# A two-layer decoder on eight cores: window scores and causal products contracted over their own head group's 32 partitions

## The chip, the cores and the metric

One Trainium2 chip, all 8 cores, each running the same program. Cores 0 to 3 compute batch row 0 and cores 4 to 7 batch row 1, each the whole row; there is no communication between cores. The metric is the device time in microseconds (us) of the slowest core. TensorE is called PE, VectorE DVE, ScalarE ACT, GpSimd POOL and SyncE SP.

## The reference, cut to what matters

The input `x` is (2, 512, 128). Each of two layers adds self-attention, cross-attention to a context of 77 tokens and a feed-forward part to `x`, each on a layer-normed `x`. The change touches the two self-attentions.

Layer 0, 16 heads of width 8, four heads sharing one of four key/value groups, window of 32 keys:

```python
q = _apply_rotary(_rms_norm(q), cos, sin) * q_gain     # k likewise, no gain
k_full = jnp.repeat(k, rep, axis=1)
mask = (pos[:, None] >= pos[None, :]) & (pos[:, None] - pos[None, :] < WINDOW)
scores = jnp.einsum('bhqd,bhkd->bhqk', q, k_full) * scale
att = jax.nn.softmax(jnp.where(mask, scores, min), axis=-1)
y = jnp.einsum('bhqk,bhkd->bhqd', att, v_full)          # then pair_mix and Wo
```

Layer 1, 16 heads of width 8, causal and without a softmax:

```python
energy = jnp.einsum('bhnd,bhmd->bhnm', q, k) * jnp.tril(ones)   # q, k after silu and rotation
out = jnp.einsum('bhnm,bhmd->bhnd', energy, v)
out = norm(out * sigmoid(x @ Wg1 @ Wg2)) * ln_w + ln_b  # then Wo
```

## The kernel before, in words

The 512 tokens of a core are two halves `b` of T = 256 tokens. Everything of a half lives in its own tiles and its own four PSUM banks, `bank[b][0..3]`. Each engine has a program written out by hand at the end of its block: a list of calls in a fixed order, in which the two halves are interleaved. An engine takes its list strictly in that order, and each call starts with its waits on semaphores, so a call whose wait is not met holds up all that is listed behind it on its engine. There is no planner. All input DMAs are issued by SP at the start and both output DMAs at the end; the change issues, moves and removes none of them.

Features lie on the partitions as head * 8 + feature, so a group of four heads takes 32 partitions. Layer 0 runs so, for a half: DVE rotates q and k (`rotate`), ACT takes the root mean squares (`rms_heads`), DVE writes the keys `kT` and four copies `q_win[.., i, ..]` of the queries, each with only the partitions of head i of each group left nonzero (`normalise_heads`, L776 and L779). ACT's `split_window_keys` (L454) then writes four copies `k_win[b][:, g, :]` of the keys, in which all partitions but those of group g are multiplied by zero. PE's `window_scores(b, g)` puts the mask into bank g with an identity matmul (L1211) and adds eight matmuls (L1215), one for each 32 queries n, over all 128 partitions: 128 columns of queries (4 heads by 32) as weights, 64 keys moving. DVE takes the maxima of a bank (`window_maxima`, L786), PE subtracts them in PSUM (`window_shift`, L1221), ACT takes the exponential (`window_exp`, L459), PE transposes (L1228), ACT copies the probabilities (`window_probs`, L464), and PE forms the values (`window_values`, L1237), `tokens_first`, `features_first` and `window_output`. `cross_setup(0)` on PE and DVE prepares the cross-attention's keys; its DVE part writes `vx`, `kx_r`, adds a bias into `rows` (L831, semaphore `bv_added`) and writes `k_stack` (L836). It uses banks 2 and 3 of half 1, which is why `window_scores(1, 2)` and `(1, 3)` wait for it. `keep_warm` (L1150) issues bf16 matmuls of zeros whose results nobody reads.

Layer 1 works in chunks of 64 tokens. DVE rotates q and k (`rotate_both`), ACT writes four masked copies of the queries (`split_queries`, L538), and DVE's `split_keys` (L890) writes four masked copies `k_groups` of the keys. `linear_states` (L1397) forms the state of each chunk from keys and values (64 tokens as contraction, 128 columns), which DVE masks (`chunk_states`, L903) and POOL sums along the chunks. `linear_products(b, g)` (L1411) forms the products of one head group within the chunks into bank g: four matmuls over 128 partitions with 64 columns as weights and 256 moving; DVE multiplies by the causal mask (`causal`, L910). Banks 2 and 3 first hold the states, so groups 2 and 3 wait for `chunk_states`. `linear_values` (L1427, L1431) adds states and products into the outputs, then come the gate (`gate_outputs`), `transpose_gated`, the norm and `linear_output`.

An f32 matmul stands in the trace as two weight loads (PEld) and two matmul records (PE).

Of the kernel before, what the change touches and what calls it, by code (L numbers as in the profile page):

```python
# [23 lines left out]
ALU = mybir.AluOpType  # L24
ACT = mybir.ActivationFunctionType
# [5 lines left out]
NB = 2  # L31
S = 512
T = S // NB
NC = T // P
H, HD = 16, 8
KVH = 4
REP = H // KVH
WIN = 32
NQ = T // WIN
# [3 lines left out]
NG = H // GH  # L43
# [8 lines left out]
CH = 64  # L52
NCH = T // CH
# [23 lines left out]
KEYS = 2 * WIN  # L77
# [13 lines left out]
def decoder_kernel(nc, d, out):  # L91
    with ExitStack() as ctx:
# [9 lines left out]
        def sems(name):  # L102
            return [sem(f"{name}_{b}") for b in range(NB)]


        bank = [[ctx.enter_context(nc.psum_tensor(f"bank{b}{i}", [P, 512], F32)) for i in range(4)]
                for b in range(NB)]
# [6 lines left out]
        def w(key, name):  # L114
            tile, where = packs[key]
            lo, hi = where[name]
            return tile[:, lo:hi]

        ident = w("a", "ident")
# [25 lines left out]
        kT = [kT_row[:, T * b:T * b + WIN + T] for b in range(NB)]  # L145
# [10 lines left out]
        q_win = sbs("q_win", [P, NQ, REP, WIN])  # L156
# [22 lines left out]
        probs = sbs("probs", [P, NSTEP, T])  # L179


        k_win = [probs[b][:, 0:5, :].rearrange("p s t -> p (s t)")[:, 0:KVH * (WIN + T)]
                 .rearrange("p (g t) -> p g t", g=KVH) for b in range(NB)]


        hT = oT_raw
# [3 lines left out]
        q_heads = [probs[b][:, 4:4 + REP, :] for b in range(NB)]  # L190
        k_groups = [probs[b][:, 8:8 + NG, :] for b in range(NB)]
        v_tok = sbs("v_tok", [P, NC, P])
# [67 lines left out]

        lin_act, lin_dve, q_split, k_split, state_sum = (sems(n) for n in
            ("lin_act", "lin_dve", "q_split", "k_split", "state_sum"))
        STATE_SC = KVH
        SILU_ACT, GATE_ACT, KEYS_ACT, STATE_DVE, CAUSAL_DVE, GATED_DVE = 2, 3, 4, 2, 2 + NG, 4 + NG
# [21 lines left out]
        NOW = slice(WIN, WIN + T)  # L286
# [4 lines left out]
        def q_block(n, width):  # L291
            return slice(width * n, width * (n + 1))
# [117 lines left out]
        def _(act):  # L410
# [37 lines left out]

            def split_window_keys(b):

                act.wait_ge(k_done[0], 1)
                act.wait_ge(k_done[b], 1)
                for g in range(KVH):
                    act.activation(k_win[b][:, g, :], kT[b], ACT.Copy, scale=w("a", "of_group")[:, g:g + 1]  # L454
                                   ).then_inc(k_split[b], 1)

            def window_exp(b, g):
# [129 lines left out]
            square_heads(1)  # L587
            split_window_keys(0)
            window_exp(0, 0)
# [7 lines left out]
            rms_heads(1)  # L597
            split_window_keys(1)
            cross_keys(0)
# [107 lines left out]
        def _(dve):  # L707
# [177 lines left out]

            def split_keys(b):

                dve.wait_ge(k_done[b], 2)
                for g in range(NG):
                    dve.tensor_scalar(k_groups[b][:, g, :], kT[b][:, NOW], w("a", "of_group")[:, g:g + 1], None, ALU.mult  # L890
                                      ).then_inc(k_split[b], 1)

            def copy_values(b):
# [194 lines left out]
            gram_weights()  # L1088
            split_keys(0)
            copy_values(0)  # L1090
# [4 lines left out]
            copy_values(1)  # L1095
            split_keys(1)
            causal(0, 2)
# [47 lines left out]
        def _(pe):  # L1145
# [32 lines left out]
            def mean_squares(b):  # L1178
                pe.wait_ge(squares[b], 1)
                pe.matmul(bank[b][0][:, :], w("a", "head_mean"), squared[b][:, :, :].rearrange("p n t -> p (n t)"),  # L1180
                          start=True, stop=True).then_inc(ms_ps[b], 1)
# [18 lines left out]

            def window_scores(b, g):

                pe.wait_ge(pack_in["m"], 16)
                pe.wait_ge(r_done[b], 2)
                pe.wait_ge(v_done[b], 1)
                pe.wait_ge(rope_parts[b], 2)
                if b and g >= 2:
                    pe.wait_ge(vx_done[0], 1)
                    pe.wait_ge(kx_done[0], KX[0])
                    pe.wait_ge(bv_added, 1)  # L1210
                pe.matmul(bank[b][g][:, :], w("m", "ident"), w("m", "win_mask" if b else "win_mask0"), start=True, stop=True)  # L1211
                pe.wait_ge(k_split[b], g + 1)
                pe.wait_ge(q_done[b], REP)
                for n in range(NQ):
                    mm = pe.matmul(bank[b][g][:, KEYS * n:KEYS * (n + 1)], q_win[b][:, n, :, :].rearrange("p i q -> p (i q)"),  # L1215
                                   k_win[b][:, g, WIN * n:WIN * n + KEYS], start=False, stop=True, skip_group_check=True)
                mm.then_inc(sc_ps[b], 1)

# [181 lines left out]

            def linear_products(b, g):

                if g == 0:
                    pe.wait_ge(q_split[b], REP)
                pe.wait_ge(k_split[b], NG + g + 1)
                if g >= 2:
                    pe.wait_ge(lin_dve[b], g - 1)
                for pair in range(NC):
                    for half in range(2):
                        n = 2 * pair + half  # L1410
                        mm = pe.matmul(bank[b][g][64 * half:64 * half + 64, q_block(pair, REP * CH)],  # L1411
                                       k_groups[b][:, g, q_block(n, CH)], q_heads[b][:, :, q_block(n, CH)],
                                       start=True, stop=True)
                mm.then_inc(sc_ps[b], 1)

# [111 lines left out]
            project_windows(1)  # L1527
            window_scores(0, 0)
            window_scores(0, 1)
            window_scores(0, 2)  # L1530
            window_shift(0, 0)
            window_scores(0, 3)
            window_shift(0, 1)
            window_shift(0, 2)
            mean_squares(1)
            window_shift(0, 3)
# [5 lines left out]
            window_values(0)  # L1542
            window_scores(1, 0)
            tokens_first(0, 0)
            tokens_first(0, 1)
            window_scores(1, 1)
            features_first(0)
            window_scores(1, 2)
            window_output(0)
            window_scores(1, 3)  # L1550
            window_shift(1, 0)
# [70 lines left out]
            linear_states(0)  # L1622
            linear_products(0, 0)
            linear_products(0, 1)
            transpose_keys(1)
            linear_products(0, 2)
            linear_products(0, 3)
            linear_states(1)
            linear_products(1, 0)
            linear_values(0, 0)  # L1630
            linear_values(0, 1)
            linear_values(0, 2)
            linear_values(0, 3)
            linear_products(1, 1)
            transpose_gated(0)
            linear_products(1, 2)
            linear_products(1, 3)
            transpose_xn(0, LN_GATE)
# [175 lines left out]
```

## Time and profile before

| | |
|---|---|
| time, median of 3 runs | 171.87 us (171.44 to 175.17) |
| span of the profiled execution, slowest core (3) | 169.4 us; the eight cores 166.5 to 169.4 |
| mean granted TensorE clock of the cores | 0.958 to 0.980 of full |
| PE busy | 146.0 us (86%), 1316 matmul records |
| PE weight loads busy | 101.5 us (60%) |
| DVE busy | 94.8 us (56%) |
| ACT busy | 81.1 us (48%) |
| POOL busy | 19.7 us (12%) |

The profile is of one execution, on its slowest core. Its own time is the span of 169.4 us, from the first to the last instruction; the median of the runs is 2.5 us above it. Layer 0's self-attention takes about 10 to 57 us of it, layer 1's 92 to 127 us. Matmuls are pipelined and their ends are modelled, so PE busy overstates how full the array is: the distance between starts says more.

### The profile page before, as it was taken

To read this page: it belongs to the slowest core of one execution; us is meant where nothing else is said; L and a number is where in the kernel's file an instruction comes from. 1 tells how busy PE (TensorE), PEld (TensorE's weight loads), DVE (VectorE), ACT (ScalarE), POOL (GpSimd) and SP (SyncE) were. 2 spreads that over 40 slices of the span, in tenths; PEclk is the share of its full clock that TensorE was granted. 3 is DMA by queue.
4 is the path that set the end of the run, shared out by engine and by line. 5 is a ranking of instruction groups with operands and counts; after the bars stand their busy time and mean duration, and the time that the engine had idled before them with its cause. 6 is when DMAs were issued, how large, how long until landed. Compare 5 with 4: busy or idle time off the path is not lost.

```text
span 169.4 us, 3316 instructions; the slowest of 8 cores (166.5 to 169.4 us)
## 1 busy us (share of the span) xinstructions
PE 146.0 (86%) x1316; PEld 101.5 (60%) x1316; DVE 94.8 (56%) x274; ACT 81.1 (48%) x185; POOL 19.7 (12%) x51
## 2 busy tenths in 40 slices
PE   6369999979998799797888798898979999998852
PEld 2056897969877456454767575575754654456622
DVE  0064535396608927672425899916578971441692
ACT  3123704870476346576886775302252859553010
POOL 8300000000010050010010004710101000011030
PEclk9956999999999969999999999999999999999996
DMA  4898810000000000000000000000000000000002
GB/s 74 247 318 306 314 48 0 0 6 0 0 6 0 0 4 0 0 0 4 0 0 0 0 0 6 0 4 4 0 4 0 0 0 2 4 0 0 0 2 62
DMA packets 2737, 5.99 MB, mean 35 GB/s; under 512 B 464, under 2 KB 1633, under 8 KB 2594
## 3 DMA queue, kind: packets, MB, share of 16 engines
q1 hardware_dynamic: 2722, 5.78, 11.0%
q8 instruction: 10, 0.16, 0.4%
q14 instruction: 5, 0.04, 0.1%
HBM read 5.52 MB, written 0.26 MB: 34 GB/s over the span
## 4 chain that ended last, share of the span: by engine, by line
PE 56%; DVE 22%; ACT 12%; DMA 4%; issue 3%; SPq 1%; DVEq 0%
PE bank L1215 8%; PE bank L1160 7%; PE bank L1322 5%; DMA X<-in_x 4%; PE bank L1331 4%; PE bank L1341 4%; DVE shift L855 3%; PE bank L1431 3%; PE bank L1164 3%; PE bank L1487 2%; DVE stats L723 2%; PE bank L1300 2%; PE bank L1155 2%; ACT L412 2%; PE bank L1427 1%
## 5 line engine op out<-in xcount | busy, mean ns | idle before, releaser
L367 POOL TENSOR_TENSOR X<-X,rows 128x256 f32<-128x256 f32 x8 | 5.8, 725 | 115.2 <-DVE xn L731 93.0
L417 ACT ACTIVATE lnv<-mv,eps 128x2 f32<-128x2 f32 x14 | 4.1, 296 | 26.3 <-DVE mv L726 26.2
L1215 PEld LDWEIGHTS bank<-probs,q_win 128*128 128x128 f32 x128 | 15.3, 192 | 2.1 <-ACT probs L454 1.8
L1215 PE MATMUL bank<-probs,q_win 128*128 128x64 f32 x128 | 15.3, 273 | 1.3 <-DVE q_win L779 1.3
L855 DVE TENSOR_REDUCE shift<-bank 128x4 f32<-128x308 f32 x32 | 12.9, 468 | 1.5 <-PE bank L1300 1.5
L1322 PE MATMUL bank<-q_stack,k_stack 100*103 100x256 f32 (+1 forms) x48 | 11.9, 328 | 1.6 <-ACT q_stack L503 1.1
L1150 PE MATMUL bank<-zeros 128*128 128x512 bf16 x36 | 10.7, 449 | 1.3 <-POOL zeros L338 1.3
L846 DVE SCALAR_TENSOR_TENSOR q_stack<-bank,pack_b,q_stack 32x256 fp32r<-32x256 f32 x16 | 6.9, 472 | 8.8 <-ACT q_stack L496 8.7
L1322 PEld LDWEIGHTS bank<-q_stack,k_stack 100*103 100x103 f32 (+1 forms) x48 | 6.7, 167 | 7.9 <-ACT q_stack L503 2.8
L736 DVE TENSOR_TENSOR X<-X,bank 128x256 f32<-128x256 f32 x12 | 5.0, 421 | 11.0 <-PE bank L1164 9.1
L1155 PE MATMUL bank<-pack_a,xn 128*128 128x128 f32 x24 | 6.5, 332 | 5.0 <-DVE xn L731 4.9
L723 DVE BATCH_NORM_STATS2 stats<-X 128x6 f32<-128x128 f32 x24 | 5.8, 285 | 8.3 <-DMA X<-in_x 7.9
L786 DVE TENSOR_REDUCE shift_b<-bank 128x8 bf16<-128x512 f32 x8 | 5.5, 686 | 6.3 <-PE bank L1215 6.1
L1160 PE MATMUL bank<-xnT_row,pack_b 128*128 128x256 f32 x32 | 9.0, 423 | 0.0
L1341 PE MATMUL bank<-probs,pack_b 103*32 103x256 f32 (+1 forms) x96 | 8.9, 407 | 0.0
L1155 PEld LDWEIGHTS bank<-pack_a,xn 128*128 128x128 f32 x24 | 3.3, 147 | 9.3 <-issue 5.3
L509 ACT ACTIVATE probs<-bank,mask_col 103x512 f32<-103x512 f32 (+1 forms) x12 | 7.8, 686 | 1.9 <-PE bank L1322 1.9
L496 ACT ACTIVATE q_stack<-bank,pack_b 128x256 fp32r<-128x256 f32 x16 | 6.7, 483 | 4.0 <-PE bank L1160 3.9
L509 ACT ACTIVATE probs<-bank 103x512 f32<-103x512 f32 (+1 forms) x12 | 6.9, 596 | 3.0 <-PE bank L1322 2.8
L1331 PE MATMUL bank<-probs,vx 103*32 103x256 f32 (+1 forms) x96 | 8.3, 390 | 0.0
L459 ACT ACTIVATE win_exp<-bank 128x512 f32<-128x512 f32 x8 | 4.3, 600 | 7.7 <-PE bank L1221 7.7
L1411 PE MATMUL bank<-probs 128*64 128x256 f32 x64 | 8.0, 387 | 0.0
(204 smaller groups left out, 299.1 us busy)
## 6 DMA issues: line engine op xcount, KB each, us to landing
pack_b<-in_pack_b SPq DMA_DIRECT2D x1, 1272.5 KB, 11.8
pack_e<-in_pack_e SPq DMA_DIRECT2D x1, 782.0 KB, 13.5
pack_a<-in_pack_a SPq DMA_DIRECT2D x1, 709.5 KB, 9.1
pack_c<-in_pack_c SPq DMA_DIRECT2D x1, 514.0 KB, 9.9
pack_d<-in_pack_d SPq DMA_DIRECT2D x1, 481.0 KB, 11.6
pack_a<-in_pack_a SPq DMA_DIRECT2D x1, 400.0 KB, 6.1
pack_m<-in_pack_m SPq DMA_DIRECT2D x1, 328.0 KB, 9.8
w_up<-in_w_up SPq DMA_DIRECT2D x1, 260.0 KB
```

What stands on the lines that cost most here:

```text
L509: act.activation(probs[b][0:hi - lo, 2 * p:2 * p + 2, :], halves(bank[b][1 + p % 2])[0:hi - lo], ACT.Exp, bias=mask_col[0:hi - lo, p // 2: ...
L723: dve.bn_stats(stats[b][:, c, :], norm_source(b, ln)[:, c, :]).then_inc(stats_done[b], 1)
L846: dve.scalar_tensor_tensor(q_stack[b][low, g, :], bank[b][g][low, 0:T], w("b", f"bq{l}")[low, g:g + 1], q_stack[b][low, g, :].bitcast(F32) ...
L855: dve.tensor_reduce(shift[b][:, c, g, 0:GH], bank[b][g][:, 0:GK].rearrange("p (h k) -> p h k", k=S2), AX.X, ALU.max).then_inc(xa_max[b], 1)
L1150: pe.matmul(target[:, :], zeros[:, 0:P], zeros[:, :], start=True, stop=True)
L1155: mm = pe.transpose(bank[b][0][:, tok(c)], norm_target(b, ln, c), ident)
L1160: return pe.matmul(target, weights, xnT[b][:, NOW], start=True, stop=True)
L1215: mm = pe.matmul(bank[b][g][:, KEYS * n:KEYS * (n + 1)], q_win[b][:, n, :, :].rearrange("p i q -> p (i q)"), k_win[b][:, g, WIN * n:WIN * ...
L1322: mm = pe.matmul(halves(bank[b][1 + p % 2])[0:hi - lo, n, :], k_stack[l][0:STACK, g, :, :].rearrange("p h s -> p (h s)")[:, lo:hi], q_stac ...
L1331: pe.matmul(bank[b][3][WIN * g:WIN * (g + 1), 0:T], vx[l][0:hi - lo, r, g, :], probs[b][0:hi - lo, NG * r + g, :], start=(r == 0), stop=(r ...
L1341: mm = pe.matmul(bank[b][0][WIN * g:WIN * (g + 1), 0:T], w("b", "same_head")[0:hi - lo, WIN * r:WIN * (r + 1)], probs[b][0:hi - lo, NG * r ...
L1411: mm = pe.matmul(bank[b][g][64 * half:64 * half + 64, q_block(pair, REP * CH)], k_groups[b][:, g, q_block(n, CH)], q_heads[b][:, :, q_bloc ...
```

## The change

In layer 0, `window_scores` takes all four groups at once. For each n it issues four matmuls, group g reading only its own 32 partitions of `q_win` and of `kT` itself, into bank g. `split_window_keys`, `k_win` and their semaphore are gone. The four masks move to a call of their own, `window_masks(b)`, which for half 1 waits for `vx_done`, `kx_done` and `bv_added` ahead of the first mask. The banks' semaphore `sc_ps` is raised four times at the end, by the matmuls of the last n. In layer 1, `linear_products(b)` does the same with four chunks and four groups, from `kT` and `q_heads`; `split_keys` and `k_groups` are gone, and it waits for both `chunk_states` of its half at its head. PE's order changes as the last part shows.

```diff
@@ act
-            def split_window_keys(b):
-                act.wait_ge(k_done[0], 1)
-                act.wait_ge(k_done[b], 1)
-                for g in range(KVH):
-                    act.activation(k_win[b][:, g, :], kT[b], ACT.Copy, scale=w("a", "of_group")[:, g:g + 1]
-                                   ).then_inc(k_split[b], 1)
...
@@ dve
-            def split_keys(b):
-                dve.wait_ge(k_done[b], 2)
-                for g in range(NG):
-                    dve.tensor_scalar(k_groups[b][:, g, :], kT[b][:, NOW], w("a", "of_group")[:, g:g + 1], None, ALU.mult
-                                      ).then_inc(k_split[b], 1)
...
@@ pe
-            def window_scores(b, g):
+            def window_masks(b):
                 pe.wait_ge(pack_in["m"], 16)
                 pe.wait_ge(r_done[b], 2)
                 pe.wait_ge(v_done[b], 1)
                 pe.wait_ge(rope_parts[b], 2)
-                if b and g >= 2:
+                if b:
                     pe.wait_ge(vx_done[0], 1)
                     pe.wait_ge(kx_done[0], KX[0])
                     pe.wait_ge(bv_added, 1)
-                pe.matmul(bank[b][g][:, :], w("m", "ident"), w("m", "win_mask" if b else "win_mask0"), start=True, stop=True)
-                pe.wait_ge(k_split[b], g + 1)
+                for g in range(KVH):
+                    pe.matmul(bank[b][g][:, :], w("m", "ident"), w("m", "win_mask" if b else "win_mask0"),
+                              start=True, stop=True)
+
+            def window_scores(b):
+                pe.wait_ge(k_done[0], 1)
+                pe.wait_ge(k_done[b], 1)
                 pe.wait_ge(q_done[b], REP)
                 for n in range(NQ):
-                    mm = pe.matmul(bank[b][g][:, KEYS * n:KEYS * (n + 1)], q_win[b][:, n, :, :].rearrange("p i q -> p (i q)"),
-                                   k_win[b][:, g, WIN * n:WIN * n + KEYS], start=False, stop=True, skip_group_check=True)
-                mm.then_inc(sc_ps[b], 1)
+                    for g in range(KVH):
+                        group = slice(WIN * g, WIN * (g + 1))
+                        mm = pe.matmul(bank[b][g][:, KEYS * n:KEYS * (n + 1)],
+                                       q_win[b][group, n, :, :].rearrange("p i q -> p (i q)"),
+                                       kT[b][group, WIN * n:WIN * n + KEYS], start=False, stop=True, skip_group_check=True)
+                        if n == NQ - 1:
+                            mm.then_inc(sc_ps[b], 1)
...
-            def linear_products(b, g):
-                if g == 0:
-                    pe.wait_ge(q_split[b], REP)
-                pe.wait_ge(k_split[b], NG + g + 1)
-                if g >= 2:
-                    pe.wait_ge(lin_dve[b], g - 1)
-                for pair in range(NC):
-                    for half in range(2):
-                        n = 2 * pair + half
+            def linear_products(b):
+                pe.wait_ge(q_split[b], REP)
+                pe.wait_ge(k_done[b], 2)
+                pe.wait_ge(v_done[b], 2)
+                pe.wait_ge(lin_dve[b], STATE_DVE)
+                for n in range(NCH):
+                    pair, half = n // 2, n % 2
+                    for g in range(NG):
+                        group = slice(WIN * g, WIN * (g + 1))
                         mm = pe.matmul(bank[b][g][64 * half:64 * half + 64, q_block(pair, REP * CH)],
-                                       k_groups[b][:, g, q_block(n, CH)], q_heads[b][:, :, q_block(n, CH)],
+                                       kT[b][group, WIN + CH * n:WIN + CH * (n + 1)], q_heads[b][group, :, q_block(n, CH)],
                                        start=True, stop=True)
-                mm.then_inc(sc_ps[b], 1)
+                        if n == NCH - 1:
+                            mm.then_inc(sc_ps[b], 1)
...
@@ the order on pe, layer 0
-            window_scores(0, 0)
-            window_scores(0, 1)
-            window_scores(0, 2)
+            window_masks(0)
+            window_scores(0)
+            mean_squares(1)
             window_shift(0, 0)
-            window_scores(0, 3)
             window_shift(0, 1)
             window_shift(0, 2)
-            mean_squares(1)
             window_shift(0, 3)
...
-            window_scores(1, 0)
+            window_masks(1)
+            window_scores(1)
             tokens_first(0, 0)
             tokens_first(0, 1)
-            window_scores(1, 1)
             features_first(0)
-            window_scores(1, 2)
             window_output(0)
-            window_scores(1, 3)
...
@@ the order on pe, layer 1
             linear_states(0)
-            linear_products(0, 0)
-            linear_products(0, 1)
             transpose_keys(1)
-            linear_products(0, 2)
-            linear_products(0, 3)
+            linear_products(0)
             linear_states(1)
-            linear_products(1, 0)
+            linear_products(1)
             linear_values(0, 0)
             linear_values(0, 1)
             linear_values(0, 2)
             linear_values(0, 3)
-            linear_products(1, 1)
             transpose_gated(0)
-            linear_products(1, 2)
-            linear_products(1, 3)
             transpose_xn(0, LN_GATE)
```

## Rows read from the trace of the kernel before

**Rows 1.** Page of the kernel before: the chain that ended last, by engine

```profile
PE 56%; DVE 22%; ACT 12%; DMA 4%; issue 3%; SPq 1%; DVEq 0%
```

**Rows 2.** Page: costliest groups; busy us and mean ns, then idle and releaser

```profile
L1215 PEld LDWEIGHTS bank<-probs,q_win 128*128 128x128 f32 x128 | 15.3, 192 | 2.1 <-ACT probs L454 1.8
L1215 PE MATMUL bank<-probs,q_win 128*128 128x64 f32 x128 | 15.3, 273 | 1.3 <-DVE q_win L779 1.3
```

**Rows 3.** Timeline of PE, layer 0: start us, duration us, operation, [idle before]

```profile
20.00 1.97 PE L1215 MATMUL bank<-probs,q_win 128*128 128x64 f32 x16
...
32.87 1.16 PE L1237 MATMUL bank<-win_probs,v_win 64*32 64x128 f32 x64
...
35.61 1.97 PE L1215 MATMUL bank<-probs,q_win 128*128 128x64 f32 x16 [1.26 <-DVE q_win L779]
...
43.13 1.89 PE L1215 MATMUL bank<-probs,q_win 128*128 128x64 f32 x16
44.86 1.34 PE L1221 MATMUL bank<-shift_b,pack_m 128*128 128x512 bf16 x4
...
46.47 1.89 PE L1150 MATMUL bank<-zeros 128*128 128x512 bf16 x8
```

**Rows 4.** Timeline of ACT, layer 0

```profile
30.05 2.06 ACT L464 ACTIVATE win_probs<-bank 128x512 f32<-128x512 f32 x4
...
33.97 1.81 ACT L454 ACTIVATE probs<-kT_row,pack_a 128x288 f32<-128x288 f32 x4 [0.62 <-DVE kT_row L776]
```

**Rows 5.** Timeline of DVE, layer 0

```profile
28.06 0.69 DVE L786 TENSOR_REDUCE shift_b<-bank 128x8 bf16<-128x512 f32 x1 [1.47 <-PE bank L1215]
...
33.80 1.66 DVE L779 SCALAR_TENSOR_TENSOR q_win<-by_cos,gain_group,rms 128x256 f32<-128x256 f32 x4
...
37.08 0.29 DVE L831 TENSOR_TENSOR rows<-rows,bank 128x128 f32<-128x128 f32 x1
37.29 1.50 DVE L836 TENSOR_TENSOR k_stack<-kx_r,pack_b 128x616 fp32r<-128x616 f32 x2
...
39.69 1.44 DVE L786 TENSOR_REDUCE shift_b<-bank 128x8 bf16<-128x512 f32 x2
43.11 0.42 DVE L736 TENSOR_TENSOR X<-X,bank 128x256 f32<-128x256 f32 x1 [1.98 <-PE bank L1164]
...
44.26 1.50 DVE L786 TENSOR_REDUCE shift_b<-bank 128x8 bf16<-128x512 f32 x2
```

**Rows 6.** Windows, PE: stretch, length, busy (instructions), granted clock, DMA

```profile
32.00:36.00 4.00, 2.74 (x78) 1.00 0.02 4
...
56.00:60.00 4.00, 2.79 (x12) 1.00 0.00 0
60.00:64.00 4.00, 4.00 (x16) 0.57 0.01 4
```

**Rows 7.** Timeline of PE, layer 1

```profile
102.10 0.72 PE L1397 MATMUL bank<-v_tok,o_tok 64*128 64x128 f32 x8 [0.73 <-DVE v_tok L895]
102.75 1.95 PE L1411 MATMUL bank<-probs 128*64 128x256 f32 x16
...
108.10 1.08 PE L1411 MATMUL bank<-probs 128*64 128x256 f32 x8
109.11 0.65 PE L1431 MATMUL bank<-win_probs,win_exp 64*32 64x64 f32 x32
...
113.91 1.95 PE L1411 MATMUL bank<-probs 128*64 128x256 f32 x16
...
117.26 0.43 PE L1427 MATMUL bank<-qT,state 128*128 128x64 f32 x2 [0.27 <-DVE win_probs L910]
```

**Rows 8.** Timeline of DVE, layer 1

```profile
100.49 1.13 DVE L890 TENSOR_SCALAR probs<-kT_row,pack_a 128x256 f32<-128x256 f32 x4
...
108.44 0.61 DVE L903 TENSOR_TENSOR state<-bank,pack_d 128x256 f32<-128x256 f32 x2
...
116.53 0.68 DVE L910 TENSOR_TENSOR win_probs<-bank,pack_d 128x512 f32<-128x512 f32 x1
```

More of the change, by code:

```diff
@@ L179, in decoder_kernel @@
         probs = sbs("probs", [P, NSTEP, T])
-        k_win = [probs[b][:, 0:5, :].rearrange("p s t -> p (s t)")[:, 0:KVH * (WIN + T)]
-                 .rearrange("p (g t) -> p g t", g=KVH) for b in range(NB)]
         hT = oT_raw
@@ L190, in decoder_kernel @@
         q_heads = [probs[b][:, 4:4 + REP, :] for b in range(NB)]
-        k_groups = [probs[b][:, 8:8 + NG, :] for b in range(NB)]
         v_tok = sbs("v_tok", [P, NC, P])
@@ L259, in decoder_kernel @@
         gelu_done = sems("gelu_done")
-        lin_act, lin_dve, q_split, k_split, state_sum = (sems(n) for n in
-            ("lin_act", "lin_dve", "q_split", "k_split", "state_sum"))
+        lin_act, lin_dve, q_split, state_sum = (sems(n) for n in ("lin_act", "lin_dve", "q_split", "state_sum"))
         STATE_SC = KVH
@@ L587, in _ @@
             square_heads(1)
-            split_window_keys(0)
             window_exp(0, 0)
@@ L597, in _ @@
             rms_heads(1)
-            split_window_keys(1)
             cross_keys(0)
@@ L1088, in _ @@
             gram_weights()
-            split_keys(0)
             copy_values(0)
@@ L1095, in _ @@
             copy_values(1)
-            split_keys(1)
             causal(0, 2)
```

## The prediction

> **What bounds the kernel now.** I read the chain of waits by engine first: TensorE (PE) holds 56% of it, VectorE (DVE) 22%, ScalarE (ACT) 12% [rows 1]. PE leads, but not everywhere, so a saving on PE counts only where PE ends last. The costliest groups come next: the window scores (L1215) are 128 records of matmul and 128 of weight load, 15.3 us busy on either side [rows 2]. The reader should see that an f32 matmul leaves two records, and that the weight load of 128 columns sets the pace: in a row of 16 records of 1.97 us, the last record's own 0.27 us taken off, starts lie (1.97 - 0.27) / 15 = 0.11 us apart [rows 2, 3], though only 64 columns move. Eight such rows stand in layer 0, near 1.75 us each. The timeline by engine then shows the hand-overs, and the windows show the granted clock.
>
> **What row tiles cost.** The nearest rows to a tile of 32 partitions are tiles of 64. The states (L1397) load 128 columns from either half of the partitions; 8 records take 0.72 us [rows 7], (0.72 - 0.27) / 7 = 0.064 us apart with the first load in it, against 0.11 us for full height. So two row tiles of 128 columns do run abreast, loads too. The values of layer 0 (L1237), tiles of 64x32, give (1.16 - 0.27) / 63 = 0.014 us [rows 3], so starts can come much closer than I need. I take four abreast: 64 records of 0.11 / 4 = 0.0275 us, 1.75 us and 0.27 us of latency, 2.0 us for all four banks of a half. Bounds: two abreast, 3.7 us; none abreast, 64 x 0.11 + 0.2 = 7.2 us. For the causal products (L1411) 16 records take 1.95 us, (1.95 - 0.38) / 15 = 0.105 us apart [rows 7], two column tiles abreast. After, 32 records in eight tiles: 0.026 us each, 1.2 us a half; two row tiles abreast would make it 2.0 us, none 3.6 us.
>
> The Trainium skill (TensorE: Matmul & The Clock Gate, "Measured speedup vs the span model") puts four row tiles of 32 partitions at 3.07 times, not 4. By that rule one half's scores would take about 2.5 us and the two halves together 1.0 us more than in my sum. No row here shows four row tiles.
>
> **Layer 0, first half.** Before, the fourth bank of scores is done at 28.06, where its maximum starts [rows 5]. After, the masks (four, 0.22 us each, the spacing of (1.89 - 0.38) / 7 [rows 3]) run from about 19.6, the scores end near 22.5. What is late next is DVE: its maxima took 1.50 us for two [rows 5], so four need 3.0 us in a row, where before three of them hid under PE's scores. The last shift is in at 25.6 and the last exponential at 26.2, against 30.1 before, after which ACT's four copies of probabilities take 2.06 us [rows 4]. So the half is 3.9 us earlier, not 5. ACT's key copies of this half were ready while PE did other work: removed, they save nearly nothing by themselves.
>
> **Layer 0, second half.** ACT's root mean squares follow the copies, so `q_win` of half 1 moves with them: 33.80 [rows 5] becomes 29.9, done 31.5. ACT's four key copies (1.81 us from 33.97 [rows 4]) go; they delayed nothing that q_win did not (the scores waited for q_win at 35.61 [rows 3]), but `copy_outputs` of half 0 stood behind them. The new cost is a wait: `window_masks(1)` now waits at its head for `bv_added`, which came 37.37 - 35.46 = 1.9 us after q_win [rows 5]. Queued behind it on PE are all scores of half 1 and the whole output of half 0 (transposes, `window_output`). So masks start at 33.4, scores at 34.3, end 36.3; the token transposes (eight records 0.11 us apart, 0.9 us) end 37.2. DVE then normalises outputs (39.69 less the end of k_stack, 37.29 + 1.50: about 1 us [rows 5]), takes two maxima (1.5 us), adds to X and takes statistics (1.15 us, from 43.11 to the maxima at 44.26 [rows 5]) and two more maxima: 41.9. Before, the last maximum ended at 44.26 + 1.50 = 45.76 [rows 5]. Net for layer 0: 3.9 us. Of the 10.5 us that PE no longer works there, the rest becomes idle PE.
>
> **Layer 1.** DVE's split of keys goes, twice 1.13 us [rows 8]. But DVE now has to wait for the products of half 0, which start only behind the states of half 0 and the key transposes of half 1, and about 1.2 us of the 2.2 is lost there again: the last state (108.44 + 0.61 before [rows 8]) comes at 108.0. But `linear_products(1)` now waits for that state ahead of its first matmul (before only banks 2 and 3 did), and `linear_values(0, 0)` is queued behind it: 108.0 + 1.0 = 109.0 against 109.11 [rows 7]. Here the gain is 0.1 us. The products between the values of half 0 and the gate transpose go, 0.4 us on the path; the 1.95 us of products at 113.91 lay under DVE, whose last causal product at 116.53 [rows 8] still releases PE, which stood at 117.26 [rows 7]. Net 0.4 us.
>
> **Sum without the clock.** 3.9 + 0.4 = 4.3 us: the profiled span of 169.4 becomes 165.1. The median of the runs, 171.87, is 2.5 us above that span, and I carry the 2.5 over: 167.6.
>
> **The clock.** From 56 to 60 us PE was busy 2.79 of 4.00 us at a granted clock of 1.00; in the 4 us behind it the grant was 0.57 [rows 6], a mean between 2.4 and 1.2 GHz, which loses 4 x 0.43 = 1.7 us of PE's time. The change makes four emptier stretches than that one: (a) 30.4 (values of half 0 done, 3.6 us ahead of 32.87 + 1.16 [rows 3]) to 33.4, PE idle in front of the masks of half 1; (b) 37.2 to 41.9, where only two transposes, an output and four shifts are left while scores filled the stretch before (1.89 us from 43.13 was one of four [rows 3]); (c) 102.4 to 108.0, where products (1.95 us from 102.75, one of two such pairs [rows 7]) shrink to 1 us; (d) 113.2 to 116.9, where the 1.95 us of filler at 113.91 is gone. PE-bound work stands behind each: masks and scores; transposes and eight warming matmuls (L1150, 1.89 us [rows 3]), which at half clock only cost; products and values of half 0; values of half 1. A fall costs up to 1.7 us, less where DVE or ACT hides it. I count two full falls' worth over the four places: 3.4 us, with ends of 0 and 6.8. The forecast is 167.6 + 3.4 = 171.0 us, no change that can be told.
>
> The Trainium skill (same page, "What's actually happening") says that "the default state is throttled, and activity releases the throttle"; the rows of 56 to 64 us agree with it, and it speaks against a change that empties PE.
>
> **Rivals.** (1) The clock holds, or falls once where others hide it: 167.6, with one cheap fall 168.3. For it: the grant stayed 1.00 over 32 to 36 us and behind it, with PE busy 2.74 us of the 4 [rows 6], less than from 56 to 60. Against: the new stretches are longer and emptier. 0.24. (2) Row tiles run only two abreast: 1.7 us a half more in layer 0, 0.8 in products, partly replacing idle: 167.6 + 4.2 = 171.8, and with one fall 173.5. For it: only two are seen. Against: the 0.014 us spacing. 0.08. (3) The slower side: the falls come at all four places and each lasts through the PE-bound work behind it, 2 us or more apiece. Beyond 4.3 us in all the gain is gone; beyond 7.7 us, that is 1.9 us a place, the kernel is slower by over 2%: about 176. 0.12. (4) Row tiles do not overlap at all: scores of a half are done 5.2 us later than in my sum and DVE no longer works beneath them, so layer 0 gives up 2 x 5.2 us of my sum and the products of half 1 3.6 - 1.2 = 2.4 us: 167.6 + 12.8 = 180.4. 0.03.
>
> **Numbers.** My case, the gain mostly given back by the clock, has 0.53, its own range 168.8 to 174.2. A measurement here tells about 2%, 3.4 us, from no change: faster means below 168.4, slower above 175.3. Rival 1 and the edge of my case give faster 0.26; rivals 3 and 4 give slower 0.14; the rest, 0.60, is the same. The range runs from rival 1 (167.2, the bound of a slightly better second half) to four full falls, 167.6 + 6.8 = 174.4, and leaves rivals 3, 4 and some of 1 out.
>
> **What would show it.** Scores: two rows of 64 records near 2.0 us each, with 0.0275 us between starts; 0.055 would be rival 2, 0.11 rival 4. Products: two rows of 32 records of 1.2 us. The last maximum of half 1 at 41.9. PE waiting for L831 ahead of L1211 of half 1. A granted clock under 1.00 behind each of (a) to (d); if it stays at 1.00 there, I am wrong and rival 1 holds. If DVE's last causal product of half 1 comes much before 116, layer 1 was worth more than I say.

## The result, and the profile after

The changed kernel takes 182.19 us (median of 4 runs, 181.57 to 182.81), the kernel before 171.91 us beside it: a ratio of 1.057, interval 1.052 to 1.063. It is 10.3 us slower; I had forecast 171.0 us in a range up to 174.4. The profiled execution has a span of 179.8 us on its slowest core (6), against 169.4 before; its eight cores lie between 173.0 and 179.8 us. Where a number below comes from a disturbed execution (p1, d1 and c1, whose profiles have one die slower than the other), I use the profile only as a look at the clock, not as a comparison of times.

The page of the changed kernel, its busy share and its clock line (the span in 40 slices of 4.5 us, granted TensorE clock in tenths of full):

```profile
PE 147.5 (82%) x1316; PEld 98.9 (55%) x1316; DVE 92.7 (52%) x266; ACT 78.0 (43%) x177; POOL 19.4 (11%) x51
...
PE   7199984996997898978887937948997999998853
...
PEclk9858999555599969999999985555559999999995
```

The reader should see two runs of 5 in the last line that the kernel before does not have (its mean grant was 0.96 to 0.98 of full on all cores; here it is 0.84 to 0.90): one in slices 7 to 10, one in slices 24 to 29, counted from 0. All line numbers are those of the changed kernel now: scores L1198, masks L1187, products L1396, values L1413 and L1417, warming matmuls L1125, maxima L770.

The timeline of PE, changed kernel, core 6 (start us, duration us, operation, idle before it and what ended that):

```profile
19.30 2.01 PE L1198 MATMUL bank<-kT_row,q_win 32*128 32x64 f32 x64
...
31.86 1.87 PE L1187 MATMUL bank<-pack_m 128*128 128x512 bf16 x4 [2.77 <-DVE rows L815]
33.66 3.69 PE L1198 MATMUL bank<-kT_row,q_win 32*128 32x64 f32 x64
...
45.91 3.25 PE L1125 MATMUL bank<-zeros 128*128 128x512 bf16 x8
...
104.77 1.12 PE L1396 MATMUL bank<-probs,kT_row 32*64 32x256 f32 x32 [0.25 <-DVE state L880]
...
110.14 2.01 PE L1396 MATMUL bank<-probs,kT_row 32*64 32x256 f32 x32 [1.25 <-DVE state L880]
112.08 1.08 PE L1417 MATMUL bank<-win_probs,win_exp 64*32 64x64 f32 x32
```

The first row of scores is what I priced: 64 records in 2.01 us, starts (2.01 - 0.27) / 63 = 0.028 us apart, where one bank took 1.97 us before [rows 3]. So four row tiles of 32 partitions run abreast, weight loads included. 64 records of the same form, those of half 1, take 3.69 us fourteen microseconds later. The products (1.12 us, later 2.01) and the values (1.08 us against 0.65 [rows 7]) show the same: nothing in the instructions differs, the clock does. The wait for the bias row (`rows`, L815) in front of the masks is there, 2.77 us.

The windows of PE of the same core (stretch, length, busy and instructions, granted clock, DMA share, GB/s):

```profile
26.00:30.00 4.00, 2.91 (x81) 1.00 0.02 4
30.00:34.00 4.00, 2.14 (x12) 0.70 0.01 2
34.00:38.00 4.00, 4.00 (x68) 0.50 0.00 0
38.00:42.00 4.00, 3.06 (x13) 0.50 0.00 0
42.00:46.00 4.00, 2.96 (x10) 0.50 0.01 4
46.00:50.00 4.00, 4.00 (x19) 0.67 0.00 0
```

and in layer 1 (all engines: PE, PEld, DVE, ACT, POOL, then the clock):

```profile
104.00:108.00 4.00, 1.83 (x36) 1.22 (x38) 2.69 (x6) 3.25 (x7) 0.37 (x3) 0.83 0.02 4
108.00:112.00 4.00, 2.75 (x38) 1.57 (x36) 1.37 (x4) 0.00 (x0) 3.13 (x9) 0.50 0.01 2
112.00:116.00 4.00, 4.00 (x104) 3.35 (x100) 0.69 (x1) 0.00 (x0) 0.00 (x0) 0.50 0.02 4
116.00:120.00 4.00, 2.73 (x52) 1.80 (x44) 1.01 (x5) 0.00 (x0) 0.00 (x0) 0.50 0.00 0
120.00:124.00 4.00, 2.11 (x32) 1.57 (x36) 2.62 (x7) 1.06 (x3) 0.00 (x0) 0.50 0.00 0
124.00:128.00 4.00, 4.00 (x80) 3.42 (x76) 1.76 (x7) 0.50 (x2) 0.00 (x0) 0.50 0.02 4
128.00:132.00 4.00, 3.94 (x60) 2.81 (x53) 0.97 (x4) 0.38 (x1) 0.72 (x1) 0.50 0.00 0
132.00:136.00 4.00, 3.20 (x13) 2.42 (x12) 2.77 (x9) 2.69 (x7) 0.00 (x0) 0.75 0.00 0
```

The fall starts behind an empty stretch, as I said. What I did not say is that it stays: 17 us in layer 0 (the missing clock of the six windows, 4 x (0.30 + 0.50 + 0.50 + 0.50 + 0.33), is 8.5 us of full clock), 27 us in layer 1. PE is busy 4.00 of 4.00 us from 112 to 116 and from 124 to 128 us, and the grant stays at 0.50; between the two PE is emptier (2.73 and 2.11 us), so this trace alone does not say whether the kind of work or the gaps kept the clock low. f4 and d1 below do. Five of eight cores have the 17 us fall; two have one of 3.4 us near 40 us instead and one has none there, and these three are the fast ones (173.0, 173.3, 174.8 us). All eight fall for 24 to 27 us in layer 1. The gap in front of the masks is much the same on cores that escape the long fall (2.68 us on core 5, 2.98 on core 2). Without the first fall half 1 of layer 0 runs as forecast. The first mask of layer 0 before (core 3) and after (core 2), then the timeline of DVE on core 2:

```profile
19.61 0.39 PE L1211 MATMUL bank<-pack_m 128*128 128x512 bf16 x1
...
18.60 0.81 PE L1187 MATMUL bank<-pack_m 128*128 128x512 bf16 x3 [0.16 <-issue]
```

```profile
31.47 0.29 DVE L815 TENSOR_TENSOR rows<-rows,bank 128x128 f32<-128x128 f32 x1
...
39.38 1.26 DVE L770 TENSOR_REDUCE shift_b<-bank 128x8 bf16<-128x512 f32 x2
```

The last of these rows on core 6, which has the long fall:

```profile
43.34 1.25 DVE L770 TENSOR_REDUCE shift_b<-bank 128x8 bf16<-128x512 f32 x2
```

The last maximum ends at 40.64 us; I had 41.9, and before it was 45.76 [rows 5]. But core 2 also began its masks 1.0 us earlier than core 3 did before. From the first mask on it takes 40.64 - 18.60 = 22.0 us, against 45.76 - 19.61 = 26.2 before: 4.1 us gained, for a forecast of 3.9. On core 6 it ends at 44.59, 26.2 us after that core's first mask (at 18.34): the fall has taken all of it back.

### The profile page after: what moved, and what is told of

The parts are those of the page before. It is cut to its first block, busy times and chain, and to the rows that moved or that the text cites. A ratio compares the mean times of both kernels' runs of the same rounds, so it can differ in the third digit from the quotient of the medians.

```text
span 179.8 us, 3277 instructions; the slowest of 8 cores (173.0 to 179.8 us)
## 1 busy us (share of the span) xinstructions
PE 147.5 (82%) x1316; PEld 98.9 (55%) x1316; DVE 92.7 (52%) x266; ACT 78.0 (43%) x177; POOL 19.4 (11%) x51
## 4 chain that ended last, share of the span: by engine, by line
PE 60%; DVE 19%; ACT 13%; issue 4%; DMA 3%; SPq 0%; DVEq 0%
PE bank L1135 10%; PE bank L1307 5%; PE bank L1417 5%; PE bank L1316 4%; DMA X<-in_x 3%; PE bank L1326 3%; PE bank L1139 3%; PE bank L1198 3%; DVE shift L839 3%; PE bank L1413 2%; PE bank L1473 2%; DVE stats L707 2%; PE bank L1285 2%; PE bank L1396 2%; DVE win_probs L887 2%
## 5 line engine op out<-in xcount | busy, mean ns | idle before, releaser
L1125 PE MATMUL bank<-zeros 128*128 128x512 bf16 x36 | 11.4, 472 | 1.3 <-POOL zeros L332 1.3
L1135 PE MATMUL bank<-xnT_row,pack_b 128*128 128x256 f32 x32 | 10.8, 491 | 0.0
L1417 PE MATMUL bank<-win_probs,win_exp 64*32 64x64 f32 x256 | 8.6, 311 | 0.0
L1135 PEld LDWEIGHTS bank<-xnT_row,pack_b 128*128 128x128 f32 x32 | 7.5, 247 | 1.9 <-issue 0.6
L424 ACT ACTIVATE xnT_row<-bank 128x256 f32<-128x256 f32 x10 | 3.8, 381 | 10.1 <-PE bank L1130 10.1
L1125 PEld LDWEIGHTS bank<-zeros 128*128 128x128 bf16 x36 | 4.2, 123 | 6.7 <-issue 3.6
L715 DVE TENSOR_SCALAR xn<-X,mv,rstd 128x128 f32<-128x128 f32 x20 | 6.0, 342 | 3.4 <-ACT rstd L414 3.3
```

The source lines that it names most:

```text
L1125: pe.matmul(target[:, :], zeros[:, 0:P], zeros[:, :], start=True, stop=True)
L1135: return pe.matmul(target, weights, xnT[b][:, NOW], start=True, stop=True)
L1417: mm = pe.matmul(dst[WIN * g:WIN * (g + 1), :], v_heads[b][r, n // 2, h, :], causal_p[b][r, n // 2, CH * h:CH * (h + 1)], start=(before[0] ...
```

## The experiments

The theory: **(A)** PE idles longer, the granted clock falls, and the small-tile work behind the gap does not bring it back; the row tiles themselves are as good as priced. The rivals: (B) the tiles or the new waits themselves cost the time; (C) the clock falls whatever fills the gaps.

**f1, all four gaps filled.** To the changed kernel:

```diff
             window_values(0)
+            pe.wait_ge(rope_parts[1], 2)
+            pe.wait_ge(squares[1], 1)
+            keep_warm(bank[1][1], 12)
             window_masks(1)
...
             window_output(0)
+            keep_warm(bank[0][2], 2)
             window_shift(1, 0)
             window_shift(1, 1)
+            keep_warm(bank[0][2], 5)
             window_shift(1, 2)
...
             linear_states(0)
+            pe.wait_ge(xnT_done[1], X_LN[LN_ATT1])
+            keep_warm(bank[1][0], 3)
             transpose_keys(1)
             linear_products(0)
+            keep_warm(bank[1][0], 6)
             linear_states(1)
+            keep_warm(bank[1][0], 4)
             linear_products(1)
...
             transpose_gated(0)
+            keep_warm(bank[0][3], 11)
             transpose_xn(0, LN_GATE)
```

> The changed kernel with 43 warming matmuls of zeros (bf16, 512 columns, 0.22 us each at full clock) put into the four stretches in which PE idles: 12 ahead of the masks of half 1, 7 around the shifts of half 1, 13 around the products of layer 1, 11 ahead of the transpose for the gate norm. Theory A (the loss is the granted clock, which falls because PE idles there, and then stays low for 17 to 27 us): the grant stays at 1.00 from 28 to 50 us and from 104 to 134 us on every core, the values of layer 1 (L1417 of the changed kernel) go back from 1.08 to 0.65 us, and the time is 167 to 170 us, below the kernel before. Theory B (row tiles of 32 partitions themselves, or the order of the waits, cost the time): the grant may rise but the time stays above 176 us. Theory C (the clock falls whatever fills the gaps, since the small-tile work behind them does not hold it): the grant still falls to 0.50 behind 106 us, 175 us or more.

Measured: 169.94 us (168.04 to 170.48) against 172.47 beside it, ratio 0.983 (0.976 to 0.991): 43 matmuls whose results nobody reads turn 5.7% slower into 1.7% faster. The windows of PE, slowest core (7):

```profile
32.00:36.00 4.00, 3.93 (x77) 1.00 0.00 0
...
106.00:110.00 4.00, 3.64 (x144) 1.00 0.02 4
...
114.00:118.00 4.00, 3.97 (x130) 1.00 0.02 4
```

The grant is 1.00 in both regions, on every core. The values of layer 1 are back at 0.65 us. A holds; C is out, and B is out as the cause of the 10.3 us, since tiles and waits are all still there (g1 below, with shorter waits, is 4.0 us faster still). The span on the slowest core is 166.1 us; my sum without the clock said 165.1. The median of the runs is 2.3 us above the 167.6 of that sum.

**f2 and f3, the fills of one layer only**: the insertions in the first two parts of that diff (19 matmuls), or in the last two (24).

> Only the 19 warming matmuls of layer 0. Theory A: the 17 us fall from 30 us goes, the 24 to 27 us fall from 105 us stays; since the time is that of the slowest core and five cores had the fall in layer 0, about 4 to 5 us of the 10.3 us come back: 176 to 179 us. Theory B: no change, 182 us.

> Only the 24 warming matmuls of layer 1. Theory A: the fall from 105 us goes, the one from 30 us stays on most cores: 173 to 177 us, and the sum of what this run and the layer-0 run give back is what the run with all fills gives back. Theory B: 182 us. Theory C: grant still 0.50 from 106 us.

Measured: 175.82 us with layer 0 filled (ratio 1.019, 1.017 to 1.022), 174.73 us with layer 1 filled (1.011, 1.006 to 1.016). Beside the 182.19 of the changed kernel they give back 6.4 and 7.5 us; both together 12.3. f2 came out just under its forecast range. The whole is less than the sum of 13.9, which I had forecast it to equal; the 1.6 us are within the spread of f1's own runs, and their cause stays open.

**f4, the same fills over 32 partitions.** As f1, but each new matmul is

```diff
+                    pe.matmul(target[:, :], zeros[WIN * i:WIN * (i + 1), 0:P], zeros[WIN * i:WIN * (i + 1), :], start=True, stop=True)
```

with one of the four row groups i per place. L1131 is the new matmul, and the lines of PE behind it lie 6 further down than in the changed kernel.

> All four places filled as in the run with all fills and for the same time, but each warming matmul contracts over 32 partitions instead of 128. If what counts for the clock is only that PE is issuing, as with full-height fills: 167 to 170 us. If small row tiles count for less (which would also explain why the grant did not come back while PE was busy with 64x32 tiles from 112 to 130 us): the grant falls as without fills, and the time is 180 us or more.

Measured: 184.41 us, ratio 1.073 (1.066 to 1.080). Timeline and windows of PE on the slowest core (1):

```profile
30.20 2.76 PE L1131 MATMUL bank<-zeros 32*128 32x512 bf16 x12
32.95 1.86 PE L1193 MATMUL bank<-pack_m 128*128 128x512 bf16 x4
34.75 3.69 PE L1204 MATMUL bank<-kT_row,q_win 32*128 32x64 f32 x64
```

```profile
26.00:30.00 4.00, 3.72 (x90) 1.00 0.04 16
30.00:34.00 4.00, 4.00 (x35) 0.87 0.02 6
34.00:38.00 4.00, 4.00 (x62) 0.50 0.00 0
```

Twelve matmuls fill the gap just as in f1, PE is busy 4.00 of 4.00 us, and the clock still falls. It is not all or nothing: in layer 0 only this core still had the long fall (five had it with no fill), in layer 1 all eight fell again, for 17 to 27 us. The places, the number and the length of the matmuls are those of f1, so what differs is the height alone. In layer 1 the low stretch is now full as well; core 0 of the same run:

```profile
111.41 4.87 PE L1131 MATMUL bank<-zeros 32*128 32x512 bf16 x11
```

```profile
112.00:116.00 4.00, 4.00 (x11) 0.50 0.00 0
116.00:120.00 4.00, 4.00 (x59) 0.50 0.00 0
120.00:124.00 4.00, 4.00 (x97) 0.50 0.01 4
```

PE is busy for 12 us without a gap, with the 11 matmuls over 32 partitions and then mostly 64x32 values, and the grant is 0.50 throughout; it comes back only at 129.2 us, behind the projection (3.75 us from 125.14).

**d1, a fill inside the low stretch**: only the last insertion of f1, 11 matmuls after the gate transpose.

> The changed kernel with only the 11 warming matmuls of full height after the gate transpose of half 0 (in the middle of the low stretch of layer 1). Theory A with recovery by full-height work: the grant still falls near 105 us, but is back at 1.00 within a few us of these matmuls, near 120 to 124 us instead of 129 to 134 us: 178 to 181 us. If recovery needs something else (a fixed length of the low state): the fall lasts 24 to 27 us as before, and the fills at half clock only add: 182 to 184 us.

Measured: 178.57 us, 3.6 us below the changed kernel. PE of its slowest core (7):

```profile
112.00:116.00 4.00, 4.00 (x84) 0.50 0.01 4
116.00:120.00 4.00, 3.32 (x70) 0.50 0.00 0
120.00:124.00 4.00, 4.00 (x11) 0.50 0.00 0
124.00:128.00 4.00, 4.00 (x111) 0.94 0.01 4
```

```profile
119.86 4.83 PE L1125 MATMUL bank<-zeros 128*128 128x512 bf16 x11
124.53 0.38 PE L1130 MATMUL bank<-pack_a,xn 128*128 128x128 f32 x2
125.01 0.65 PE L1417 MATMUL bank<-win_probs,win_exp 64*32 64x64 f32 x32
```

From 112 to 116 us PE is full, mostly with values in 64x32 tiles, at half clock, and stays there. The clock is back at 124.5 us, at the end of the 11 matmuls; the falls last 13.7 to 17.1 us on all cores, not 24 to 27. f4 had 11 matmuls of the same length at the same place over 32 partitions, and its clock did not come back there. In the changed kernel the next long row of full-height work is the projection from 131.29 us (3.29 us), and its fall ends in it, at 134.0. The same reading fits layer 0: its fall ends in the warming matmuls at 45.91. Short rows of full-height work did not end it: the four masks (1.87 us) and the token transposes (1.97 us) lie inside the low stretch.

**a1, the gap in front of the masks only**: the first insertion of f1.

> The changed kernel with only the 12 warming matmuls in front of the masks of half 1. Theory A: the 17 us fall that began near 30 us on five cores does not start there; a fall near 40 us may come instead, 3.4 us or more; the falls from 105 us stay: 176 to 179 us. If the gap in front of the masks is not what starts the long fall: 181 to 183 us.

Measured: 176.21 us, ratio 1.023 (1.016 to 1.030). No core has a fall between 17 and 53 us. So the first fall needs this one gap of 2.77 us. The gap is not enough by itself, as three cores of the changed kernel have it and no long fall. The emptier stretch around the shifts, which I had counted as a place of its own, did not fall with the first gap filled.

**p1 and p2, each part of the change alone**: the other layer's code and order as before.

> The layer 0 part of the change alone (row-tiled window scores, no key copies on ScalarE), layer 1 as before, no fills. Theory A (emptied PE stretches lose the clock, and the small-tile work behind them does not bring it back): a fall of about 17 us from 30 us on most cores, then layer 1 at full clock: the 3.9 us gained in layer 0 against about 6 to 8 us lost there, 173 to 177 us. Rival B (the two parts only cost together): 168 to 172 us.

> The layer 1 part alone, layer 0 as before. Theory A: layer 0 keeps its one fall near 60 us, layer 1 falls at about 108 us for 17 to 27 us; 0.4 us gained, 6 to 9 us lost there: 177 to 181 us. Rival B: 171 to 173 us.

Measured: p2 181.0 us, ratio 1.050 (1.045 to 1.054): layer 1's part alone, whose products shrink from two rows of 1.95 us to one of 1.12 for a half, costs 8.7 us, and all eight cores fall for 24 to 27 us in layer 1. p1 had a median of 176.3 us (175.03 to 183.50), and I leave its size open. Four of its cores have the 17 us fall from 31 us, one a short one, three none there. I had expected layer 1 at full clock behind it; four cores fell there too, two for 10.2 us and two for 3.4, and a fifth fell for 13.7 us from 72 us, though none of that code is row-tiled.

**g1, the order mended and PE filled.** To the changed kernel:

```diff
             window_values(0)
+            pe.wait_ge(rope_parts[1], 2)
+            pe.wait_ge(squares[1], 1)
+            keep_warm(bank[1][1], 5)
+            tokens_first(0, 0)
+            tokens_first(0, 1)
+            keep_warm(bank[1][1], 3)
             window_masks(1)
             window_scores(1)
-            tokens_first(0, 0)
-            tokens_first(0, 1)
             features_first(0)
+            keep_warm(bank[0][2], 2)
             window_output(0)
             window_shift(1, 0)
             window_shift(1, 1)
+            keep_warm(bank[0][2], 5)
...
             linear_states(0)
+            pe.wait_ge(xnT_done[1], X_LN[LN_ATT1])
+            keep_warm(bank[1][0], 3)
             transpose_keys(1)
             linear_products(0)
+            keep_warm(bank[1][0], 6)
             linear_states(1)
-            linear_products(1)
+            keep_warm(bank[1][0], 3)
             linear_values(0, 0)
             linear_values(0, 1)
             linear_values(0, 2)
             linear_values(0, 3)
+            linear_products(1)
             transpose_gated(0)
+            keep_warm(bank[0][3], 10)
...
@@ dve
-            causal(1, 0)
             gate_outputs(0)
+            causal(1, 0)
```

> Row tiles with the order mended and PE filled: the token transposes of half 0 go ahead of the masks of half 1 (they no longer wait behind bv_added), the values of half 0 in layer 1 go ahead of the products of half 1 (gate of half 0 ahead of the first causal product of half 1 on VectorE), and 37 warming matmuls fill what is left. Theory A: the grant holds; layer 0 about 2 us and layer 1 about 1 us earlier than with all fills in the old order: 165.5 to 168 us. If those waits were hidden: 169 to 170 us, as with all fills.

Measured: 165.9 us (165.58 to 166.21) against 172.29, ratio 0.962 (0.959 to 0.966). It beats both kernels, by 3.8% and by 9%. Timeline of PE, slowest core (3):

```profile
106.41 0.65 PE L1417 MATMUL bank<-win_probs,win_exp 64*32 64x64 f32 x32
106.99 1.12 PE L1396 MATMUL bank<-probs,kT_row 32*64 32x256 f32 x32
108.04 0.44 PE L1426 MATMUL bank<-pack_a,xn 128*128 128x128 f32 x2
108.31 2.32 PE L1125 MATMUL bank<-zeros 128*128 128x512 bf16 x10
```

The products of half 1 now fill the time in which DVE gates half 0, so the gate transpose starts right behind them without an idle row.

**g3, g2 and c1, what order, warming and tiles each give.** g3 is g1 without its 37 new warming matmuls (its expectation says 34; g1's diff has 37). g2 is g1, and c1 the kernel before, with six more warming matmuls where both have their fall near 55 us:

```diff
             features_first(1)
+            keep_warm(bank[1][1], 2)
             window_output(1)
             transpose_shift(0, 0)
-            keep_warm(bank[0][2], 1)
+            keep_warm(bank[0][2], 3)
             cross_scores(0, 0, 0, FIRST)
+            keep_warm(bank[0][2], 1)
             cross_scores(0, 0, 0, LAST)
+            keep_warm(bank[0][3], 1)
             transpose_xn(1, LN_X0)
```

> The reordered kernel with none of its 34 new warming matmuls. It separates order from warming. Theory A: the order closes part of the gap in front of the masks and puts the products of half 1 where PE idled ahead of the gate norm, but layer 1 still falls: 172 to 178 us. If the waits in the old order were the whole loss: 166 to 168 us.

> The reordered kernel with row tiles and the same six warming matmuls added. Theory A: its fall near 53 us (3.4 or 6.8 us long, on seven of eight cores) goes or shortens: 163.5 to 165.5 us, against 165.9 without them. If the fills only delay the chain there: 166 to 167 us.

> The kernel before (masked key copies, full-height scores) with six more warming matmuls around 52 to 60 us, where it has its one fall in mid-run. It separates what warming alone gives from what row tiles give. Theory A: the fall near 60 us goes or shortens on most cores, 1 to 1.7 us: 170 to 171.5 us. If warming alone were the whole gain of the reordered kernel: 166 us.

Measured: g3 173.04 us, ratio 1.006 (1.003 to 1.008); g2 165.96 us, 0.964 (0.959 to 0.970); c1 171.42 us, 0.992 (0.987 to 0.996). The order alone takes 9 of the 10 us off the changed kernel. No core has the 17 us fall any more (three have one of 3.4 us), and the waits are shorter; the two are not told apart. Layer 1 still falls for 24 to 27 us. The warming matmuls give another 7.1 us. c1 says that six warming matmuls are not the gain by themselves: with the same six the row-tiled kernel, in its new order and with its 37 others, is 5.5 us faster than the masked one. The masked kernel in such an order was not run, so how much of the 5.5 us the tiles give is open. g2 gained nothing over g1 and is a miss. The clock lines of both, g1 first:

```profile
PEclk9965999999999569999999999999999999999998
```

```profile
PEclk9969999999999998555999999999999999999998
```

The fall at slices 13 and 14 is gone from g2, and one of 13.7 us, which begins 11 us later, stands on three of its cores. On core 3 it lasts through cross-attention, whose tiles are 100 to 103 partitions high and mostly 32 columns wide, and ends at 77.9 us, behind the next projection:

```profile
68.00:72.00 4.00, 4.00 (x35) 0.50 0.00 0
```

```profile
73.26 3.75 PE L1135 MATMUL bank<-xnT_row,pack_c 128*128 128x256 f32 x8 [0.70 <-ACT xnT_row L424]
```

So row tiles are not the only work that a long fall outlasts. In layer 1 of the masked kernel, too, c1 has a fall of 10.2 us on two cores, from 116.6 us through the values to 126.8, behind the projection.

## Why the prediction was wrong

**Right:** the tiles. The row shows 0.028 us between starts, for 0.0275. The 3.07 times that I had weighed from the Trainium skill (TensorE: Matmul & The Clock Gate, "Measured speedup vs the span model", measured with 512 moving columns) was less than these rows, with 64, gave: 0.11 / 0.028 is 4.0. The products took 1.12 us for 1.2.

**Right in layer 0, 1.0 to 2.3 us too fast in all:** the schedule without the clock. Layer 0 gained 4.1 us for 3.9 up to the last maximum. That this came at 40.6 us and not at 41.9 is mostly the earlier start of that core. The new queue behind `bv_added` was real, 2.77 us of idle PE for a forecast gap of 3.0. With the clock held, f1's span was 166.1 (sum 165.1) and its median 169.94 (sum 167.6). Where the missing 1.0 and 2.3 us lie, whether in the fills or in layer 1, whose 0.4 us no run measured by itself, is open.

**Right in place, wrong in size, and it decided:** the step "The clock". I priced a fall by the one in rows 6, up to 1.7 us of PE's time, and took "two full falls' worth", 3.4 us, with an upper end of 6.8. The runs show 17 us at half clock in layer 0 and 24 to 27 us in layer 1. Their cost is 12.3 us, by what f1 gives back, in place of 3.4: of the 11.2 us between forecast and measurement this is 8.9. The error has one root: I took the length of a fall from a place where the work behind it was cross-attention scores over 100 partitions and projections over all 128, and carried it to places where the work behind it is row tiles, 64x32 values and transposes. The projection that ended it (3.05 us from 61.67 in the trace of before) stood right behind. I never asked what work would bring the clock back. The rival on the slower side had the mechanism, falls that last through the PE-bound work behind them, but priced at 2 us a place and a chance of 0.12. f4 and d1 show what it lacked: at the same place and for the same time, 11 matmuls over 128 partitions were followed by a grant of 1.00 and 11 over 32 were not. My reading is that the full-height work which the change removed had also kept the clock; f1, which puts full-height matmuls in its place, is the evidence.

**Partly wrong:** the list of places. I named four. With (a) filled (a1) none of (a) and (b) falls; without it five cores fall at (a), and two others for 3.4 us at (b), at 38.8 and 40.8 us. In layer 1 the starts lie at about 100 to 109 us, by the two rows of products, place (c); place (d) lies inside the same fall, and filling it shortens that fall (d1); whether it would start one by itself was not tried.

**Open:** why three cores of the changed kernel escape the long fall with the same gap in front of the masks, and why with 32-partition fills only one core had the long fall in layer 0, but all eight fell in layer 1. What other kinds of work do to the clock was not tried by itself; g2 had a long fall over high tiles too.

## What to carry to other kernels

Before PE work is made cheaper, ask what PE does in the time that comes free, and what kind of work stands behind the gap: if it is small tiles, a fall of the clock can cost the length of that work and not of the gap, as it did here (17 and 24 to 27 us behind gaps of up to 2.8 us). The long falls read here ended in or just behind a long row of full-height work, so look how far off the next one is. Then fill first with useful work moved up out of the queue behind a new wait (9 us here), and with warming matmuls of full height only for the rest.

## What the runs showed of the hardware

- Four row tiles of 32 partitions with 128 weight columns run abreast, loads included: 64 records in 2.01 us, against 16 records of full height in 1.97.
- With the clock at 1.2 GHz, windows in which PE was busy 4.00 of 4.00 us, mostly with 64x32 tiles (112 to 116 and 124 to 128 us of the changed kernel), passed without 2.4 GHz coming back, and so did 12 us without a gap in f4; behind 11 bf16 matmuls of full height it was back (d1), though they multiply zeros.
- With the same number of matmuls of the same length at the same places, the grant stayed at 1.00 in both layers over 128 partitions (169.9 us) and fell on all eight cores in layer 1 over 32 (184.4 us).
- A fall of 13.7 us also stood over cross-attention work in tiles of 100 to 103 partitions, with PE busy 4.00 of 4.00 us at a grant of 0.50 (g2, 68 to 72 us).
- In one execution of the changed kernel the cores with the long first fall took 177.9 to 179.8 us and those without it 173.0 to 174.8, on the same program.
